# Multiplying the identity into unread PSUM columns ahead of TensorE's long waits

## The chip, the cores and the metric

One Trainium2 chip, one of its NeuronCores, one launch. The metric is the device time of one execution in microseconds. The core has five engines with a queue of instructions each: TensorE (in the profile PE for matmuls, PEld for weight loads), VectorE (DVE), ScalarE (ACT), GpSimd (POOL) and SyncE (SP), which issues the transfers. They meet through semaphores.

## The reference

An audio tower on x of 8 sequences x 375 frames x 128, and a mixture of experts behind it, cut to what matters:

```python
h = relu(batchnorm(conv5(x, W) + b))            # 8 x 371 x 128; mean and variance over all tokens
h = h + ssm(layernorm(h))                       # inner width 256, 16 states, recurrence over the frames
h = h + experts(layernorm(h))                   # 64 experts, hidden 256, the top 42 by router weight

def ssm(x):
    x_in, z = split(x @ in_proj.T)              # 256 and 256
    xc = silu(conv3(x_in) + conv_b)
    delta, B, C = split(xc @ x_proj.T)          # 1, 16 and 16 wide
    delta = softplus(delta @ dt_w.T + dt_b)
    h_t = exp(delta * A) * h_{t-1} + delta * xc * B      # for each of 16 states
    y = (sum over states of h * C + xc * D) * silu(z)
    return layernorm(y) @ out_w.T
```

## The kernel before

Channels lie on the 128 partitions, tokens along the free axis. The inner width of 256 is two halves.

**Opening.** TensorE turns x and the weights over, makes the five-tap convolution of eight sequences in four PSUM banks `conv[0..3]` (columns 0 to 370 of 512), and ScalarE evicts each with its bias (`conv_out`). VectorE takes the moments over all eight, scales, ScalarE rectifies (`normed`). TensorE turns the tower's weights over meanwhile (L1498 to L1507, `out_flipped`). Then the first two sequences go through layer norm and projections outside the loop: mean and `var1` by matmuls with a matrix of ones (L1513, L1516), the input projection with its three taps in 12 float32 records (L1014, after `xn1_ready`), `dbc` (L489), the gate's projection (L1018), `dt0` and `dt1` (L498, a matmul with one row of weights).

**Tower.** `run` walks eight sequences of 16 states. For each state s of sequence b: TensorE spreads B over the partitions (`cast_states`, L667, into `pair`), VectorE multiplies by `dx` (L747) and scans over the frames (L753), GpSimd multiplies by C (`hc`, L765), and TensorE adds the state up with a float32 matmul by `ident` into `ysum` (`sum_states`, L680, two states later: `LAG` = 2). Around this, by the table `WHEN`, stand the pieces of other sequences: half steps `at` = 2s and 2s + 1 of `beside`. Of b - 2 the end of the routing, of b - 1 the layer norms, output projection and router, of b + 1 `dbc`, `dt0`, `dt1` and softplus, of b + 2 the first norm and projections. On each engine the order is the program order. On TensorE it is, where the change acts:

- s = 13: logits of b - 1 (L798, L799; `xn` from GpSimd), cast, sum
- s = 14: cast, sum, `z_in1` of b + 2 (L479; waits for ScalarE's eviction of the bank)
- s = 0 of the next sequence: `dbc` (L489; waits for ScalarE's `xc`), cast, sum of state 14 of the sequence before, then `comb_flip` (L804, three transposes; waits for GpSimd's `cw`), `dt0` (L498; waits for VectorE's `rest`, L588)
- s = 1: cast, sum of state 15; its end releases VectorE's `yb` (L861, shown as released by PEq L684); `dt1`
- s = 3: the mean of the gated sum (L776), which releases VectorE's centering (`cen`, L866).

Sequences are counted from 0; sequence 1 begins near 131 us, 4 near 309 us. A float32 matmul stands in the profile as two records, each with a weight load, a transpose as one. `ysum[1]` is 512 columns wide; the tower uses columns 0 to 370.

**Experts.** Six passes over 495 tokens each: up projection (three f16 matmuls a half, L1097 to L1099), gelu on ScalarE, weighting on VectorE, high and low parts, down projection (L1106 to L1108). The first group is woven with the end of the tower in `tensor_opening`; its first down projection follows two matmuls with the bias of the experts (`tensor_start`, L1113 and L1114), which start the accumulation in `opening_y[0]`, that is `ysum[1]`.

Of the kernel before, what the change touches and what calls it, by code (L numbers as in the profile page):

```python
# [30 lines left out]
P = 128  # L31
SEQS, FRAMES, DIM = 8, 375, 128
# [62 lines left out]
def done(turn):  # L95
    return turn + 1 + BIAS
# [107 lines left out]
def whole(nc, hT, ident, ones_ln, x_hi, x_lo, comb, consts, early, setup, dt_row, tower_in,  # L204
          loaded, first_in, w1, w2, out, begin):
    sems = []
    with ExitStack() as ctx:
# [8 lines left out]
        def bank(name, shape=(P, 512)):  # L216
            return ctx.enter_context(nc.psum_tensor(name, list(shape), F32))
# [11 lines left out]
        DEEP, HC_DEEP, CAST_AHEAD, AHEAD, LAG = 4, 3, 2, 2, 2  # L229
# [75 lines left out]
        ysum = [bank(f"ysum{i}") for i in range(HALVES)]  # L305
# [6 lines left out]
        opening_y = [ysum[1], ysum[0]]  # L312
        flip = [ysum[i][:].rearrange("p (a b) -> p a b", b=P) for i in range(2)]
        conv = [pair[i // 2][:, i % 2 * 512:(i % 2 + 1) * 512] for i in range(4)]
# [11 lines left out]
        def sem(name):  # L326
            sems.append(ctx.enter_context(nc.semaphore(name)))
            return sems[-1]
# [6 lines left out]
        conv_ready, conv_out, stats_ready = sem("conv_ready"), sem("conv_out"), sem("stats_ready")  # L335
# [111 lines left out]
        def hit(at, name, when=WHEN):  # L447

            return at == (name if isinstance(at, str) else when.get(name))
# [31 lines left out]
        def dt_tensor(pe, b, at):  # L481
            if hit(at, "dbc"):
                pe.wait_ge(ev["xc_ready"], done(b))
                pe.wait_ge(ev["raw_ready"], done(4 * b + 3))
                if b == 1:
                    pe.wait_ge(ev["zg_ready"], done(b))
                pe.wait_ge(ev["dtabs_ready"], done(2 * b - 1))
                for h in range(HALVES):
                    last = pe.matmul(pre[:, 0:T], xp_T[:, h, :], xc[b % 3][:, h, :], start=(h == 0), stop=(h == 1))  # L489
                last.then_inc(ev["dbc_ready"], 1)  # L490
            for h in range(HALVES):
                if hit(at, f"dt{h}"):
                    if h == 0:
                        pe.wait_ge(ev["drow_ready"], done(b))
                        pe.wait_ge(ev["rest_ready"], done(b))
                    else:
                        pe.wait_ge(ev["dtabs_ready"], done(2 * b))
                    pe.matmul(pre[:, 0:T], dt_row[0:1, h * P:(h + 1) * P], dbc[0:1, :], start=True, stop=True  # L498
                              ).then_inc(ev["dt_ready"], 1)
# [160 lines left out]
        def cast_states(pe, b, s):  # L660

            q, n = b % 2, NS * b + s
            if s == 0:
                pe.wait_ge(ev["bc_ready"], done(b))
            pe.wait_ge(ev["scan_done"], done(n - 2))
            for h in range(HALVES):
                last = pe.matmul(scan_in(s % 2)[:, h * T:(h + 1) * T], pick[:, s:s + 1].broadcast_to([P, P]), bc[q][:],  # L667
                                 start=True, stop=True)
            last.then_inc(ev["b_cast"], 1)

        def sum_states(pe, b, s):

            n = NS * b + s
            if s == 0:
                pe.wait_ge(ev["y_ready2"], done(b - 1))
                if b == 0:
                    pe.wait_ge(ev["zg_ready"], done(1))
            pe.wait_ge(ev["hc_ready"], done(n))
            for h in range(HALVES):
                last = pe.matmul(ysum[h][:, 0:T], ident[:], hc[n % HC_DEEP][:, h, :], start=(s == 0), stop=(s == NS - 1))  # L680
            last.then_inc(ev["summed"], 1)
            if s == NS - 1:
                pe.wait_ge(ev["summed"], done(n))
                pe.sem_inc(ev["ysum_ready"], 1)  # L684

        def scan_tensor(pe, b, s, beside):
            beside(0)
            if s + CAST_AHEAD < NS:
                cast_states(pe, b, s + CAST_AHEAD)
            elif b + 1 < SEQS:  # L690
                cast_states(pe, b + 1, s + CAST_AHEAD - NS)
            if s >= LAG:
                sum_states(pe, b, s - LAG)
            elif b > 0:
                sum_states(pe, b - 1, s - LAG + NS)
            beside(1)

        def decays(act, b, s):
# [362 lines left out]
        def span(buf, b):  # L1061
            return buf[:, bass.ds(b * WIDE, WIDE)]
# [8 lines left out]
        def wait_split(pe, grp, count):  # L1071

            if grp < EARLY:
                pe.wait_ge(early_lo, SPLITS * grp + count)
            else:
                pe.wait_ge(split_lo, SPLITS * (grp - EARLY) + count)

        def cast_bank(k):

            return pre if k < ONE_CAST else cast[k % 2]  # L1080

        def spread(pe, b, grp, k, bank):

            if isinstance(k, int) and k < ONE_CAST:
                pe.wait_ge(m_ready, done(GROUP * k - 1))
            elif isinstance(k, int) and k == ONE_CAST:
                pe.wait_ge(ev["comb_ready"], done(SEQS - 1))
            else:
                pe.wait_ge(m_ready, done(GROUP * k - GROUP - 1))
            pe.matmul(bank[:, 0:WIDE], sel[:, bass.ds(P * grp, P)], span(comb, b), start=True, stop=True).then_inc(cast_ready, 1)  # L1090

        def up(pe, b, grp, j, n):

            for h in range(HALVES):
                pe.wait_ge(gelu_done, done(2 * (n - 2) + h))
                w_h, w_l = (weight(part, 0, grp, j, h) for part in range(2))
                pe.matmul(up_bank[j % 2][h][:, 0:WIDE], w_h, span(x_hi, b), start=True, stop=False)  # L1097
                pe.matmul(up_bank[j % 2][h][:, 0:WIDE], w_h, span(x_lo, b), start=False, stop=False)  # L1098
                pe.matmul(up_bank[j % 2][h][:, 0:WIDE], w_l, span(x_hi, b), start=False, stop=True).then_inc(up_ready[h], 1)  # L1099
# [11 lines left out]
        def tensor_start(pe, b, into):  # L1111

            pe.matmul(into[:, 0:WIDE], b2_hi[:], span(comb, b), start=True, stop=False)  # L1113
            pe.matmul(into[:, 0:WIDE], b2_lo[:], span(comb, b), start=False, stop=False)  # L1114
# [9 lines left out]
        def tensor_opening(pe):  # L1124

            for k, (grp, p) in enumerate(OPENING):
                for j in range(GROUP):
                    to_k, to_j = (k, j + UP_AHEAD) if j + UP_AHEAD < GROUP else (k + 1, j + UP_AHEAD - GROUP)
                    to_grp, to_p = OPENING[to_k] if to_k < len(OPENING) else (0, 2)
                    if to_j == 0:  # L1130
                        if to_p == 0:
                            wait_split(pe, to_grp, 2)
                        if to_k == 2:
                            pe.wait_ge(ev["xlo_ready"], done(SEQS - 2))
                        if to_k == len(OPENING):
                            pe.wait_ge(ev["xlo_ready"], done(SEQS - 1))
                        if to_k >= ONE_CAST:
                            spread(pe, to_p, to_grp, to_k, cast_bank(to_k))
                    up(pe, to_p, to_grp, to_j, GROUP * to_k + to_j)
                    if to_j == 1 and 0 < to_k < ONE_CAST:  # L1140
                        spread(pe, to_p, to_grp, to_k, cast_bank(to_k))
                    if j == 0 and grp == 0:
                        tensor_start(pe, p, opening_y[p])
                    if p == 0 and j % (GROUP // 2) == 0:
                        wait_split(pe, grp, 3 + j // (GROUP // 2))
                    down(pe, k, grp, j, grp == GROUPS - 1 and j == GROUP - 1, opening_y[p])
                    chains(pe, post_tensor, GROUP * k + j)
                    if k == len(OPENING) - 1 and j == 2:
                        turn_back(pe, 0, opening_y[0])
# [309 lines left out]
        def _(pe):  # L1459
# [24 lines left out]
            for b in range(SEQS):  # L1484
# [4 lines left out]
                for k in range(TAPS):  # L1489
                    last = pe.matmul(conv[b % 4][:, 0:T], wT[:, k, :], xT[:, b * FRAMES + k:b * FRAMES + k + T],  # L1490
                                     start=(k == 0), stop=(k == TAPS - 1))
# [15 lines left out]
                last = pe.transpose(out_bank[:, h * P:(h + 1) * P], out_rows[:, h * P:(h + 1) * P], ident[:])  # L1507
            last.then_inc(out_flipped, 1)

            pe.wait_ge(ones_ready, 1)  # L1510
            for b in range(2):
                pe.wait_ge(normed, b + 1)
                pe.matmul(first_mean[b][:, 0:T], ones_ln[:], tokens(hT, b), start=True, stop=True).then_inc(ev["mean1"], 1)  # L1513
            for b, sq in enumerate((sq1[:], sq_b)):
                pe.wait_ge(ev["sq1_ready"], done(b))
                pe.matmul(first_mean[b][:, 0:T], ones_ln[:], sq, start=True, stop=True).then_inc(ev["var1"], 1)  # L1516
            pe.wait_ge(in_copied, 1)
            pe.wait_ge(ev["xn1_ready"], done(0))
            for h in range(HALVES):
# [7 lines left out]
            for h in range(HALVES):  # L1527
                first_z_in(pe, 0, xn1, h)
            dt_tensor(pe, 0, "dt0")
            dt_tensor(pe, 0, "dt1")  # L1530
            pe.wait_ge(ev["xn1_ready"], done(1))
            pe.wait_ge(bias_ready, 1)
# [219 lines left out]
```

## Time and profile before

| | |
|---|---|
| median of 3 runs | 1565.18 us (1558.37 to 1571.32) |
| the profiled execution | 1571.17 us, span 1569.4 us |
| TensorE busy in the span | 1431.5 us (91%) |
| VectorE, ScalarE, GpSimd busy | 1107.4, 1225.8, 984.5 us |
| mean granted clock of TensorE | 0.955 of 2.4 GHz |

Durations below are of the profiled execution. TensorE's clock has two levels, 2.4 and 1.2 GHz; the profile gives the granted share of the full one over a stretch (`PEclk`), so 0.50 is the lower level throughout. A row of the timeline gives start, duration, engine, line, operation, output and inputs, shape and number of records, and in brackets the engine's idle time before it with what ended it. Matmuls are pipelined: the time of a row includes the way of the last result through the array, so the distance between starts says more of the pace.

### The profile page before, as it was taken

The page shows a single profiled execution, that of the slowest core. Times are in us where ns is not written, and L with a number is a line of the kernel's source. Part 1 is how long each engine was busy: PE and PEld are TensorE (multiplying, and loading weights), DVE is VectorE, ACT ScalarE, POOL GpSimd, SP SyncE. Part 2 cuts the span into 40 slices and gives each one's busy share as a digit, 9 for nine tenths or more (in the row PEclk, how much of TensorE's full clock was granted, in tenths as well). Part 3 has the DMA queues.
Part 4 walks back from the last instruction along what each step waited for, and adds up shares of the span by engine and source line. Part 5 has one row for each costly group of instructions (what it writes and reads, how often), then busy time and mean ns, then how long its engine had stood idle before and what let it go on. Part 6 is the DMA issues. An engine that isn't in the chain of part 4 may idle for free.

```text
span 1569.4 us, 21023 instructions
## 1 busy us (share of the span) xinstructions
PE 1431.5 (91%) x6057; PEld 695.7 (44%) x6057; DVE 1107.4 (71%) x1220; ACT 1225.8 (78%) x1873; POOL 984.5 (63%) x566
## 2 busy tenths in 40 slices
PE   8677798788876888999999999999999999999997
PEld 5333444444433433444444444444444444444443
DVE  1497988988989976799999555555555555555553
ACT  2687786786774578888888888888888888888885
POOL 1067876877967665766667556566556566556564
PEclk9789988987988999999999999999999999999999
DMA  3022121222222200011110000000000000000000
GB/s 91 20 53 69 50 67 48 70 57 51 67 61 56 71 14 27 18 50 55 55 54 28 7 8 1 0 1 7 1 0 1 5 2 0 0 1 7 1 0 8
DMA packets 39569, 46.31 MB, mean 30 GB/s; under 512 B 5836, under 2 KB 37310, under 8 KB 39486
## 3 DMA queue, kind: packets, MB, share of 16 engines
q1 hardware_dynamic: 39486, 45.30, 10.6%
q8 instruction: 41, 0.67, 0.2%
q14 instruction: 42, 0.34, 0.1%
HBM read 43.57 MB, written 1.71 MB: 29 GB/s over the span
## 4 chain that ended last, share of the span: by engine, by line
PE 52%; POOL 21%; issue 17%; DVE 6%; ACT 3%; DMA 1%; POOLq 0%; SPq 0%; DVEq 0%; ACTq 0%
POOL m_lo L1280 11%; PE ysum L1106 7%; PE ysum L1107 7%; PE ysum L1108 7%; PE pair L1097 7%; PE pair L1098 7%; PE pair L1099 7%; POOL hc L765 5%; PE ysum L680 2%; PE pair L1490 2%; DVE hs L753 2%; POOL dt_q L601 1%; POOL rs L417 1%; PE pre L498 1%; DVE pair L747 1%
## 5 line engine op out<-in xcount | busy, mean ns | idle before, releaser
L1280 POOL TENSOR_TENSOR m_lo<-m,m_hi 128x990 f16<-128x990 f32 x288 | 620.3, 2155 | 371.3 <-ACT m_hi L1193 370.4
L1187 ACT ACTIVATE m<-pair,b_T 128x495 f32<-128x495 f32 x768 | 488.2, 673 | 119.8 <-PE pair L1099 119.1
L1193 ACT CAST m_hi<-m 128x990 f16<-128x990 f32 x384 | 387.8, 1010 | 23.0 <-DVE m L1274 22.4
L1274 DVE TENSOR_TENSOR m<-m,pre 128x990 f32<-128x990 f32 x216 | 254.9, 1183 | 177.7 <-ACT m L1187 166.5
L1274 DVE TENSOR_TENSOR m<-m,post 128x990 f32<-128x990 f32 x168 | 198.7, 1184 | 148.8 <-ACT m L1187 148.5
L1106 PE MATMUL ysum<-m_hi,w_all 128*128 128x495 f16 x768 | 287.7, 375 | 12.5 <-POOL m_lo L1280 8.1
L1097 PE MATMUL pair<-x_hi,w_all 128*128 128x495 f16 (+1 forms) x768 | 287.2, 374 | 3.0 <-DVE yb L861 2.3
L1108 PE MATMUL ysum<-m_hi,w_all 128*128 128x495 f16 x768 | 287.0, 374 | 0.0
L1098 PE MATMUL pair<-x_lo,w_all 128*128 128x495 f16 (+1 forms) x768 | 287.0, 374 | 0.0
L1099 PE MATMUL pair<-x_hi,w_all 128*128 128x495 f16 (+1 forms) x768 | 286.8, 373 | 0.0
L1107 PE MATMUL ysum<-m_lo,w_all 128*128 128x495 f16 x768 | 286.5, 373 | 0.0
L765 POOL TENSOR_TENSOR hc<-hs,cs 128x742 f32<-128x742 f32 x128 | 210.4, 1650 | 110.2 <-DVE hs L753 95.6
L753 DVE TENSOR_TENSOR_SCAN hs<-dA,pair 128x742 f32<-128x742 f32 x128 | 217.1, 1696 | 2.8
L680 PE MATMUL ysum<-hc,ident 128*128 128x371 f32 x512 | 207.9, 534 | 1.4 <-issue 0.9
L705 ACT ACTIVATE dA<-delta,a_neg 128x370 f32<-128x370 f32 x256 | 136.9, 592 | 12.4 <-POOL delta L607 8.1
L680 PEld LDWEIGHTS ysum<-hc,ident 128*128 128x128 f32 x512 | 106.6, 216 | 51.3 <-issue 17.8
L747 DVE TENSOR_TENSOR pair<-dx,pair 128x742 f32<-128x742 f32 x128 | 117.7, 919 | 8.0 <-POOL dx L633 6.0
L1106 PEld LDWEIGHTS ysum<-m_hi,w_all 128*128 128x128 f16 (+1 forms) x768 | 75.0, 98 | 106.8 <-issue 17.0
L1097 PEld LDWEIGHTS pair<-x_hi,w_all 128*128 128x128 f16 (+1 forms) x768 | 75.3, 98 | 90.5 <-ACT m L1187 2.8
L1280 DVE TENSOR_TENSOR m_lo<-m,m_hi 128x990 f16<-128x990 f32 x96 | 115.1, 1199 | 0.0
L1099 PEld LDWEIGHTS pair<-x_hi,w_all 128*128 128x128 f16 (+1 forms) x768 | 75.1, 98 | 86.8 <-issue 1.1
L1108 PEld LDWEIGHTS ysum<-m_hi,w_all 128*128 128x128 f16 (+1 forms) x768 | 75.0, 98 | 86.7 <-issue 0.8
(262 smaller groups left out, 1286.4 us busy)
## 6 DMA issues: line engine op xcount, KB each, us to landing
cs<-c_rows SPq DMA_DIRECT2D x128, 185.5 KB, 3.0
stage<-in_L_ffn_w_dram SPq DMA_DIRECT2D x32, 512.0 KB, 3.9
out_dram<-o_rows SPq DMA_DIRECT2D x6, 192.0 KB
rows<-in_x_dram SPq DMA_DIRECT2D x1, 704.0 KB, 7.9
rows<-in_x_dram SPq DMA_DIRECT2D x1, 512.0 KB, 5.9
wrow<-in_L_tok_W_dram SPq DMA_DIRECT2D x1, 320.0 KB, 3.1
out_dram<-o_rows SPq DMA_DIRECT2D x5, 55.5 KB
rows<-in_x_dram SPq DMA_DIRECT2D x1, 256.0 KB, 3.5
```

The source lines that it names most:

```text
L680: last = pe.matmul(ysum[h][:, 0:T], ident[:], hc[n % HC_DEEP][:, h, :], start=(s == 0), stop=(s == NS - 1))
L765: pool.tensor_tensor(hc[n % HC_DEEP][:], hs[n % HC_DEEP][:], over_halves(cs[s % DEEP][:]), ALU.mult).then_inc(ev["hc_ready"], 1)
L1097: pe.matmul(up_bank[j % 2][h][:, 0:WIDE], w_h, span(x_hi, b), start=True, stop=False)
L1098: pe.matmul(up_bank[j % 2][h][:, 0:WIDE], w_h, span(x_lo, b), start=False, stop=False)
L1099: pe.matmul(up_bank[j % 2][h][:, 0:WIDE], w_l, span(x_hi, b), start=False, stop=True).then_inc(up_ready[h], 1)
L1106: pe.matmul(into[:, 0:WIDE], w_h, m_hi[j % BUFS][:, h, :], start=False, stop=False)
L1107: pe.matmul(into[:, 0:WIDE], w_h, m_lo[j % BUFS][:, h, :], start=False, stop=False)
L1108: mm = pe.matmul(into[:, 0:WIDE], w_l, m_hi[j % BUFS][:, h, :], start=False, stop=last and h == HALVES - 1)
L1187: act.activation(m[j % BUFS][:, h, :], up_bank[j % 2][h][:, 0:WIDE], ACT.Gelu, scale=1 / (XSCALE * WSCALE), bias=b1_T[:, bass.ds(BLOCKS * ...
L1193: act.copy(m_hi[j % BUFS][:], m[j % BUFS][:]).then_inc(hi_ready, 1)
L1274: dve.tensor_tensor(m[j % BUFS][:], m[j % BUFS][:], bank[:, 0:WIDE].unsqueeze(1).broadcast_to([P, HALVES, WIDE]), ALU.mult).then_inc(m_rea ...
L1280: eng.tensor_tensor(m_lo[j % BUFS][:], m[j % BUFS][:], m_hi[j % BUFS][:], ALU.subtract).then_inc(lo_ready[LO_ON[j]], 1)
```

## The change

A helper `keep_awake` issues `times` float32 matmuls of `ident` by `ident`, 128 columns each, into columns 384 to 511 of a bank. Nothing reads what they leave: the tower reads columns 0 to 370, and at the first expert `tensor_start` begins the accumulation anew behind them. They increment no semaphore. They stand at

- the opening: 12 before `mean1`, behind a new wait for all eight `conv_out`; 10 between `var1` and the wait for `xn1_ready`; 5 between `dt0` and `dt1`
- each sequence of the tower: 5 at the start of s = 13 (before the logits; in sequence 0 too), 3 before the second half step of s = 14 (before `z_in1`), and from sequence 1 on 9 at the start of s = 0 (before `dbc`) and 5 in its second half (before `comb_flip` and `dt0`)
- the first expert: 8 before `tensor_start`.

That is 8 in sequence 0, 22 in each of seven others and 35 outside, 197 matmuls or 394 records. Nothing is removed or moved.

```diff
+        def keep_awake(pe, bank, times, start=True):
+
+            for _ in range(times):
+                pe.matmul(bank[:, 512 - P:512], ident[:], ident[:], start=start, stop=start)
+
+        AWAKE = {26: 5, 0: 9, 1: 5, 29: 3}
+
         def scan_tensor(pe, b, s, beside):
+            if b > 0 or s > LAG:
+                keep_awake(pe, ysum[1], AWAKE.get(2 * s, 0), False)
             beside(0)
             if s + CAST_AHEAD < NS:
                 cast_states(pe, b, s + CAST_AHEAD)
...
                 sum_states(pe, b - 1, s - LAG + NS)
+            if (b > 0 and s < LAG - 1) or s > LAG:
+                keep_awake(pe, ysum[1], AWAKE.get(2 * s + 1, 0), False)
             beside(1)
...
                     if j == 0 and grp == 0:
+                        if p == 0:
+                            keep_awake(pe, opening_y[p], 8)
                         tensor_start(pe, p, opening_y[p])
...
             last.then_inc(out_flipped, 1)
 
+            pe.wait_ge(conv_out, SEQS)
+            keep_awake(pe, conv[0], 12)
             pe.wait_ge(ones_ready, 1)
...
+            keep_awake(pe, conv[1], 10)
             pe.wait_ge(in_copied, 1)
             pe.wait_ge(ev["xn1_ready"], done(0))
...
             dt_tensor(pe, 0, "dt0")
+            keep_awake(pe, conv[1], 5)
             dt_tensor(pe, 0, "dt1")
```

## Rows read from the trace of the kernel before

**Rows 1.** Stages: length, busy PE, PEld, DVE, ACT, POOL; clock, DMA, GB/s.
```profile
40.70:77.50 36.80, 22.91 (x57) 11.97 (x56) 16.16 (x43) 25.57 (x47) 0.00 (x0) 0.80 0.07 22
...
303.00:365.00 62.00, 50.81 (x156) 27.03 (x156) 54.07 (x80) 45.83 (x86) 46.96 (x32) 0.89 0.23 59
...
630.00:1569.40 939.40, 926.10 (x4416) 430.88 (x4414) 610.32 (x499) 790.70 (x1095) 583.07 (x273) 1.00 0.04 13
```

**Rows 2.** What VectorE waited for, 180 to 455 us (total, times, longest).
```profile
DVE yb L861 <- PEq L684: 12.4, 5, 2.5
DVE top L883 <- PE post L799: 10.2, 5, 2.2
DVE cen L866 <- PE post L776: 9.1, 5, 1.9
```

**Rows 3.** TensorE in time, 299 to 331 us (start, us; last: idle before, releaser).
```profile
299.64 0.43 PE L798 MATMUL post<-rw_neg,xn 128*128 128x64 f32 x2 [1.48 <-POOL xn L623]
300.00 0.43 PE L799 MATMUL post<-rb,ones_row 1*128 1x64 f32 x2
...
307.66 0.89 PE L479 MATMUL pre<-xn,z_T 128*128 128x371 f32 x2 [0.94 <-ACT raw L520]
...
312.54 1.52 PE L489 MATMUL pre<-xc,xp_T 128*128 128x371 f32 x4 [2.42 <-ACT xc L525]
...
317.48 0.55 PE L804 MATMUL post<-ident,cw 128*128 128x128 f32 x3 [1.86 <-POOL cw L941]
318.60 1.57 PE L498 MATMUL pre<-dbc,dt_row 1*128 1x371 f32 x2 [0.58 <-DVE rest L588]
...
320.70 2.68 PE L680 MATMUL ysum<-hc,ident 128*128 128x371 f32 x4
...
329.99 1.41 PE L680 MATMUL ysum<-hc,ident 128*128 128x371 f32 x4
```

**Rows 4.** Busy time and clock of short stretches of that sequence.
```profile
301.40:304.80 3.40, 3.40 (x10) 2.10 (x9) 2.18 (x5) 0.99 (x6) 3.40 (x3) 0.50 0.18 56
308.00:312.50 4.50, 2.12 (x8) 0.93 (x6) 4.07 (x21) 4.47 (x9) 2.42 (x2) 1.00 0.20 44
...
318.50:328.70 10.20, 9.95 (x17) 4.56 (x18) 6.99 (x7) 7.06 (x14) 5.66 (x5) 0.50 0.10 37
```

**Rows 5.** The same work in sequence 1 and in sequence 4, busy and clock.
```profile
137.20:146.60 9.40, 8.92 (x29) 4.32 (x28) 8.46 (x10) 8.91 (x16) 5.89 (x4) 0.98 0.10 26
...
317.90:330.70 12.80, 12.07 (x27) 5.78 (x26) 8.41 (x10) 8.43 (x15) 7.67 (x5) 0.60 0.16 44
```

**Rows 6.** TensorE in time, short float32 records in the opening.
```profile
39.11 0.60 PE L1498 MATMUL pre<-ident,tap_rows 128*128 128x128 f32 x4
39.55 0.38 PE L1498 MATMUL post<-ident,tap_rows 128*128 128x128 f32 x2
...
57.22 0.50 PE L1523 MATMUL ysum<-vec,out_T 128*128 128x1 f32 x4
```

**Rows 7.** TensorE, then ScalarE, in time, the rest of the opening.
```profile
43.82 1.49 PE L1513 MATMUL pair<-hT,ones_ln 128*128 128x371 f32 x4 [3.06 <-ACT hT L1596]
...
51.18 6.20 PE L1014 MATMUL pair<-xn,in_T 128*128 128x371 f32 x12 [2.42 <-DVE xn L1009]
...
55.27 0.57 ACT L1023 ACTIVATE xc<-pair,vec 128x371 f32<-128x371 f32 x1
57.42 0.57 ACT L1023 ACTIVATE xc<-pair,vec 128x371 f32<-128x371 f32 x1 [1.58 <-PE pair L1014]
```

**Rows 8.** TensorE, then VectorE, in time, sequence 1.
```profile
138.45 0.89 PE L498 MATMUL pre<-dbc,dt_row 1*128 1x371 f32 x2
...
141.14 1.11 DVE L861 SCALAR_TENSOR_TENSOR yb<-xc,vec,ysum 128x371 f32<-128x371 f32 x2 [0.83 <-PEq L684]
```

**Rows 9.** TensorE in time, the first expert.
```profile
550.90 0.62 PE L1114 MATMUL ysum<-comb,b_lo 128*128 128x495 f16 x1
553.09 0.57 PE L1106 MATMUL ysum<-m_hi,w_all 128*128 128x495 f16 x1 [1.56 <-DVE m_lo L1280]
```

## The prediction

> **What bounds the kernel now.** I read the clock by stretch first. The last 940 us, the expert passes, run at the full clock (2.4 GHz) with TensorE busy 926 of 939 us [rows 1]; nothing in the diff touches them except their first expert. The opening and the tower are different: 0.80 and 0.89 of the clock, so TensorE spends part of each at 1.2 GHz, while it isn't the busiest engine there: in one sequence of the tower VectorE is busy 54 of 62 us, TensorE 51 [rows 1]. So a slower TensorE costs only where VectorE waits for it. The waits of VectorE come next [rows 2]: over 275 us of tower it waited 12.4 us for the sum over states (`yb`, 5 times 2.5), 10.2 us for the logits (5 times 2.0) and 9.1 us for the mean of `post` (5 times 1.8). Almost nothing else keeps it idle. These waits are what a faster TensorE could give back.
>
> Then the order of work in one sequence [rows 3] beside its clock [rows 4]. Two stretches are slow. Stretch A: TensorE waits 1.48 us for `xn`, does the short logits matmuls, and falls to half clock at 301.4 for one spell. Stretch B: it waits for `cw` (1.86 us), does three transposes, waits 0.58 us, and falls at 318.5, at the moment at which `dt0` starts; it stays at half clock for 10.2 us, through `dt0`, two sums (each 2.68 us; 1.41 at full clock later in this view), `dt1` and most of the mean. VectorE's waits for `yb` and for the mean lie inside B.
>
> What B costs is in the trace twice. Sequence 1 does the same nine VectorE instructions, from `rest` to the centering, at 0.98 of the clock in 9.4 us; sequence 4 does them at 0.60 in 12.8 us [rows 5]. That is 3.4 us. Sequence 1 still waited 0.83 us before `yb` [rows 8] because its `dt0` came late behind a slow sum; without that some 8.8 us are left. So B at full clock is worth 3.4 to 4.0 us a sequence. I take 3.9.
>
> **The change, part by part.**
>
> One fill: a float32 matmul of 128 columns, two records with two weight loads. No row has it. From below: transposes, records of 128 columns with a load each, start at 39.11 and, four on, at 39.55, so 0.11 us apart; four plain float32 records of one column take 0.50 us with the tail of the last, so hardly less: the load sets the pace [rows 6]. Two records: 0.22 us. From above: logits calls, also two records with two loads, start 0.36 us apart [rows 3], though they alternate between 128-row and one-row weights. I take 0.22, as the transposes have the fill's shape. At half clock twice that, 0.44.
>
> Stretch A, 5 fills before the logits: 1.1 us inside a wait of 1.48. Hidden. At 0.36 it is 1.8 and the logits come 0.3 us late. The 3 fills before `z_in1` cost 0.66 us inside a wait of 0.94. If the clock holds, the last logits record and the cast behind it shrink, and VectorE gets `top` and the next product 0.6 us sooner (part of the 2.0 in rows 2).
>
> Stretch B, 9 fills before `dbc`: 2.0 us inside a wait of 2.42; hidden, 0.9 late at the upper price. 5 fills before `comb_flip`: 1.1 us inside 1.86. Hidden at either price.
>
> Do they hold the clock? After A's fills 0.4 us of idling is left before the logits. After B's, TensorE still has about 0.8 us idle, 0.5 us of transposes, 0.6 idle and `dt0`, which uses one row of the array. Rows 4 show a wait that did not lower the clock: the 2.42 us before `dbc`, with matmuls around it (2.1 us busy in 4.5). The thin stretch left in B is some 2.9 us with little in it, a bit longer than this one and shorter than the 3.9 that fell each time. So I count half. When it falls it falls later, by up to 1.5 us, behind `dt0` instead of on it, and the sum for `yb` is partly done by then; I give that 2 us, half of the whole. B is then worth 0.5 x 3.9 + 0.5 x 2 = 3.0 us, in five sequences 15 us. A, held somewhat more than half the time, 0.4 us x 5 = 2 us.
>
> The Trainium skill speaks against this step: TensorE: Matmul & The Clock Gate, section "Why this matters for your kernels", warns only of idle gaps longer than any one wait in rows 3. By that rule the clock would not fall in such waits, the fills would have nothing to keep, and only their costs would be left. The trace disagrees: it fell after a wait of 1.48 us (rows 4).
>
> The opening. 12 fills, 2.6 us, in the 3.06 us before `mean1`; the added wait on `conv_out` holds everything behind it on TensorE, but `mean1` needs `normed`, which comes after the same eight evictions, so it ends nothing later. 10 fills, 2.2 us, in the 2.42 us before the first input projection. Its 12 records now take 6.2 us at 0.64 of the clock; at the 0.31 us a record that full speed gives (1.41 for four, tail included, rows 3) 3.8, so 2.4 less. Evicting that projection is on the path: ScalarE waited 1.58 us for it [rows 7] and, being held by its own queue till then, gains no more than that here; the first var1 at full clock makes everything behind it, ScalarE's queue too, 0.9 us earlier. Together 1.6 + 0.9 = 2.5 us. The bounds are 0 and 3.3. 5 fills before `dt1`: 1.1 us in a longer wait for ScalarE. Hidden.
>
> Sequence 1 has no `comb_flip`, and `dt0` starts there right behind a sum, without a wait [rows 8]. Its 5 fills are plain delay: 1.1 us late, and `yb`, for which VectorE already waits, is late by as much. +1.1, upper bound 2.2 (half clock). Its 9 fills vanish in a wait several times as long, which lowers the clock anyway.
>
> Sequences 0, 6 and 7 have fills where TensorE waits for VectorE's scans or not at all; VectorE doesn't wait for it there, so up to 1 us of lateness is absorbed. Counted 0, bounds 0 and +2.
>
> First expert: the clock has fallen where the 8 fills would start, at the two bias matmuls [rows 9]. At half clock they take 3.5 us where 1.56 us are free, so the first down projection is 2 us late; but they let the clock return one spell earlier, and a dozen matmuls of 495 columns (0.62 us each there, tail included; 495 columns alone are 0.41 at 1.2 GHz and 0.21 at 2.4) then run at full clock, which gives back 12 x 0.2 = 2.4 us. Counted 0, bounds -1 and +2.
>
> Sum: -15 - 2 - 2.5 + 1.1 = -18.4 us. From the span of 1569.4 us: 1551.0. That execution took 1571.17 us, the median of the three runs is 1565.18; from the median the same saving gives 1546.8, so 1547 us, 1.2% faster.
>
> **The rivals.**
> 1. The fills hold the clock in A and B each time. 5 x (3.9 + 0.6) + 2.5 - 1.1 = 23.9 us: 1541 us. For it: B's remaining thin stretch is close to one that held. Against: `dt0` and `dt1` fill one row only, and the clock stayed low for 10.2 us though TensorE was busy 9.95 of them [rows 4].
> 2. No change: the clock falls as before in A and B, since the idle left next to logits and one-row work is enough; only the opening pays. 2.5 - 1.1, at most 5: 1560 to 1565 us. The skill's gap rule would give a result here too: costs alone, +1.1 us, 1566; the rows speak so clearly against it that it has 0.02.
> 3. Slower: fills run at half clock, because the clock has already fallen or because products with the identity don't keep it up. Then 5 fills cost 2.2 us against 1.48 before the logits, +0.7 each time straight onto VectorE's `top`; 5 before `comb_flip` +0.4; 9 before `dbc` 4.0 against 2.42, +1.6. Five sequences: 13.5 us. With the opening (12 and 10 fills, +2.2 and +2.0) and sequence 1 (+2.2) some 20 us: 1585 us. It decides once a fill costs over 0.3 us in A or 0.27 in front of `dbc`. Against it: sums over states also multiply by `ident`, and TensorE stays at full clock through them.
>
> **How the numbers follow.** Chances: the forecast (clock held in part, 11 to 21 us saved) 0.42; rival 1 0.22; rival 2 0.27, with 0.02 of it for the gap rule; rival 3 0.09. What a measurement of this kernel can tell from no change is about 1%, 15.7 us. Faster by more than that: all of rival 1 and three quarters of the forecast, 0.53. Slower by more: rival 3 at its full size, 0.06. The rest, 0.41, is the same. The range must reach rival 1 with the upper saving in the opening (1538) and most of rival 2 (1565).
>
> **What the profile after would show.** Held: the clock of a tower sequence at 0.95 or more, `dt0` 0.9 us, each sum 1.4, VectorE's waits for `yb` and mean under 0.5 us, a sequence of 57 us instead of 62. Late fall: half-clock spells that begin behind `dt0`. Fill price: start-to-start 0.22. Opening: first input projection under 4.5 us. Wrong if the fills stand 0.36 or 0.44 apart, if `dbc` starts where the last fill ends, or if another engine (ScalarE, GpSimd) takes the place of TensorE in VectorE's waits.

## The result: 0.8% faster, and much steadier

The changed kernel takes 1551.21 us in the median of 22 runs (1549.44 to 1552.88). The kernel before, timed beside it in 22 runs, takes 1567.18 us (1549.45 to 1572.61). The medians are 1.0% apart. Over all runs the averages are 1563.6 and 1551.0 us, 0.8% apart, and the ratio of the times is 0.9922, with an interval of 0.9897 to 0.9948. The forecast was 1547 us, with a range that had to reach from 1538 to 1565.

The two spreads say more than the ratio. The kernel before has two groups of times: six of its runs took 1549 to 1554 us, eleven 1569 to 1573, and five lie between. The changed one stays within 3.5 us, at the low end, so it is faster than the high group and no faster than the low one. The profile of before that the prediction worked from took 1571.17 us, an execution of the high group. In the last three comparisons below (e9_no_tail, e11_no_expert, e10_double) the ratios leave out three of the 11 runs of before, of 1571.1 to 1571.4 us, as slow, though their mean clock of 0.954 to 0.955 is that of the rest of the high group; with them these ratios would be 0.2% lower.

The profiled execution after (1551.22 us), the head of its page:

```profile
span 1549.3 us, 21811 instructions
...
PE 1444.4 (93%) x6451; PEld 728.4 (47%) x6451; DVE 1111.5 (72%) x1220; ACT 1225.9 (79%) x1873; POOL 985.0 (64%) x566
```

TensorE is busy 13 us more than before, in a span 20 us shorter. Its mean granted clock went from 0.955 to 0.979. The kernel's lines have moved by 11 to 15; L689 is the matmul of `keep_awake`. Next, sequences 1, 2, 3, 5 and 7 of the tower, each from its first product on VectorE to the next one's (the last to `yb`), and all behind it, after (columns as in rows 1):

```profile
127.30:183.90 56.60, 48.95 (x176) 28.13 (x177) 51.34 (x58) 44.30 (x82) 43.84 (x30) 0.94 0.22 58
183.90:243.60 59.70, 52.20 (x198) 30.56 (x197) 54.34 (x81) 44.79 (x85) 46.22 (x32) 0.93 0.26 61
243.60:301.00 57.40, 52.46 (x203) 31.23 (x202) 54.12 (x80) 44.87 (x85) 46.34 (x32) 0.95 0.26 63
...
358.40:417.40 59.00, 50.97 (x199) 29.94 (x198) 54.39 (x81) 45.64 (x85) 46.72 (x32) 0.96 0.24 62
...
473.00:530.20 57.20, 47.17 (x197) 27.08 (x195) 55.27 (x100) 29.01 (x59) 37.49 (x26) 1.00 0.25 62
530.20:1549.30 1019.10, 995.32 (x4723) 463.39 (x4723) 667.44 (x577) 857.18 (x1192) 629.72 (x296) 0.99 0.04 13
```

and the same stretches before:

```profile
130.60:186.60 56.00, 47.50 (x148) 25.88 (x149) 50.52 (x57) 44.19 (x82) 43.76 (x29) 0.88 0.23 58
186.60:247.80 61.20, 50.81 (x159) 27.23 (x158) 53.73 (x80) 44.80 (x85) 46.23 (x32) 0.89 0.24 60
247.80:309.30 61.50, 50.71 (x157) 27.02 (x156) 53.91 (x80) 44.98 (x85) 46.37 (x32) 0.89 0.21 59
...
370.80:432.20 61.40, 51.84 (x157) 27.80 (x156) 53.62 (x80) 45.55 (x85) 46.62 (x32) 0.86 0.26 59
...
491.90:548.10 56.20, 45.27 (x154) 23.03 (x152) 54.22 (x99) 28.86 (x58) 37.41 (x26) 0.93 0.26 63
548.10:1569.40 1021.30, 994.78 (x4707) 461.74 (x4707) 667.44 (x577) 856.82 (x1192) 629.41 (x296) 0.99 0.04 13
```

Sequences 2, 3 and 5 are 1.5, 4.1 and 2.4 us shorter (4 and 6, not shown, 4.1 and 4.1), at a clock of 0.93 to 0.98 instead of 0.86 to 0.89. Sequence 0 (not shown) is 1.1 us shorter, sequence 1 is 0.6 us longer and sequence 7 1.0 us; the rest is 2.2 us shorter. What VectorE waited for in 275 us of tower after, beside [rows 2]:

```profile
DVE top L894 <- PE post L810: 8.3, 5, 1.7
DVE yb L872 <- PEq L684: 3.7, 5, 1.7
...
DVE cen L877 <- PE post L787: 1.5, 1, 1.5
```

12.4 us for `yb` have become 3.7, 9.1 for the mean 1.5. The logits' wait shrank only from 10.2 to 8.3; how much of the rest is the logits' own work was not taken apart.

The opening on TensorE, after, beside [rows 7]:

```profile
40.39 2.84 PE L689 MATMUL pair<-ident 128*128 128x128 f32 x24
43.63 1.49 PE L1528 MATMUL pair<-hT,ones_ln 128*128 128x371 f32 x4 [0.39 <-ACT hT L1613]
...
47.08 2.39 PE L689 MATMUL pair<-ident 128*128 128x128 f32 x20
50.27 3.98 PE L1025 MATMUL pair<-xn,in_T 128*128 128x371 f32 x12 [0.80 <-DVE xn L1020]
```

24 records of fill take 2.84 us and 20 take 2.39, so a record costs 0.11 and a fill 0.225 us, as the transposes of [rows 6] said. The 12 records of the first input projection take 3.98 us instead of 6.20. VectorE's first product of the scan starts at 75.44 us instead of 77.56. Of these 2.1 us 0.2 come from ahead of the first fill: the transposes that start at 39.11 in [rows 6] start at 38.91 here.

Sequence 2 is the worst of those after. Its TensorE:

```profile
184.72 2.17 PE L689 MATMUL ysum<-ident 128*128 128x128 f32 x18
187.30 1.52 PE L489 MATMUL pre<-xc,xp_T 128*128 128x371 f32 x4 [0.41 <-ACT xc L525]
...
190.21 1.27 PE L689 MATMUL ysum<-ident 128*128 128x128 f32 x10
192.02 0.55 PE L815 MATMUL post<-ident,cw 128*128 128x128 f32 x3 [0.53 <-POOL cw L952]
193.14 0.86 PE L498 MATMUL pre<-dbc,dt_row 1*128 1x371 f32 x2 [0.58 <-DVE rest L588]
...
194.26 2.43 PE L680 MATMUL ysum<-hc,ident 128*128 128x371 f32 x4
196.84 1.57 PE L498 MATMUL pre<-dbc,dt_row 1*128 1x371 f32 x2
...
202.94 1.41 PE L680 MATMUL ysum<-hc,ident 128*128 128x371 f32 x4
```

The fills stand in the waits (9 before `dbc`, 0.41 us of waiting left; 5 before `comb_flip`, 0.53 left), `dt0` takes 0.86 us at full clock, and then, in the sum behind it (2.43 us; 1.41 at 202.94), the clock has fallen after all. In [rows 3] it had fallen at `dt0`.

The sequences that came out 4.1 us shorter have half-clock spells too, but elsewhere. At the turn from sequence 2 to 3:

```profile
242.11 1.47 PE L479 MATMUL pre<-xn,z_T 128*128 128x371 f32 x2 [1.89 <-ACT raw L520]
...
244.00 2.26 PE L680 MATMUL ysum<-hc,ident 128*128 128x371 f32 x4
...
248.10 1.41 PE L489 MATMUL pre<-xc,xp_T 128*128 128x371 f32 x4
```

Behind its 3 fills TensorE still waits 1.89 us for `raw` here, and the clock falls at `z_in1` (1.47 us; 0.89 in [rows 3]) and is back before `dbc`, which starts where the last fill ends. VectorE waits for none of this, and the work behind `dt0` then runs at full clock. The same happens at the turn from 5 to 6 (415.93 us); at the turn from 3 to 4 the clock is low from 293.5 to 297 us, right behind the logits. So in none of the three is it a clock that never falls; how much of the gain is owed to the place of the fall, and how much to the fills behind it, this one execution doesn't tell.

### The profile page after: what moved, and what is told of

Same layout as the page of the kernel before. It is cut to its first block, busy times and chain, and to the rows that moved or that the text cites. A ratio compares the mean times of both kernels' runs of the same rounds, so it can differ in the third digit from the quotient of the medians.

```text
span 1549.3 us, 21811 instructions
## 1 busy us (share of the span) xinstructions
PE 1444.4 (93%) x6451; PEld 728.4 (47%) x6451; DVE 1111.5 (72%) x1220; ACT 1225.9 (79%) x1873; POOL 985.0 (64%) x566
## 4 chain that ended last, share of the span: by engine, by line
PE 50%; POOL 24%; issue 17%; DVE 5%; ACT 3%; DMA 1%; POOLq 0%; SPq 0%; DVEq 0%; ACTq 0%
POOL m_lo L1293 12%; PE ysum L1117 7%; PE ysum L1118 7%; PE ysum L1119 7%; PE pair L1108 7%; PE pair L1110 7%; PE pair L1109 7%; POOL hc L776 7%; PE pair L1503 2%; DVE hs L764 1%; POOL rs L417 1%; POOL dt_q L601 1%; PE ysum L680 1%; POOL yb L637 1%; PE post L787 1%
## 5 line engine op out<-in xcount | busy, mean ns | idle before, releaser
L680 PE MATMUL ysum<-hc,ident 128*128 128x371 f32 x512 | 192.5, 501 | 1.4 <-issue 0.9
L680 PEld LDWEIGHTS ysum<-hc,ident 128*128 128x128 f32 x512 | 98.4, 201 | 46.3 <-issue 8.6
```

## The experiments

Every kernel ran with the kernel before on the same chip, 12 runs where no other number is given.

**The kernel before again.**

> The kernel before, unchanged, to see its own spread with the granted clock of each run. Its times so far lie in two groups, near 1551 and near 1570 us, with some between. Theory (the place at which TensorE's clock falls is a matter of where a run starts against the clock's own rhythm): the runs near 1570 have a mean clock near 0.955, those near 1551 one of 0.97 or more, and the median ratio to the kernel before is 1.00. Rival (something other than the clock, transfers for one): fast and slow runs show the same clock.

Median 1568.04 us (1552.98 to 1571.72), ratio 0.9991 (0.9948 to 1.0034). Each run with its mean clock: the six of 1570 to 1572 us have 0.953 to 0.956, the three at 1553 have 0.969 to 0.970, 1558 has 0.966, 1565.7 has 0.962. The 35 runs of before beside them line up the same way (1549.23 at 0.971, 1562 at 0.960, 1567 to 1572 at 0.953 to 0.956). The same program, the same data: time and mean clock go together. What picks the group no run here shows: nothing was measured of what differs between the starts. Nor was an execution of before of the low group profiled.

**The opening alone.**

```diff
-        AWAKE = {26: 5, 0: 9, 1: 5, 29: 3}
+        AWAKE = {}
...
-                        if p == 0:
-                            keep_awake(pe, opening_y[p], 8)
```

> The change's 27 fills in the opening alone, none in the tower or at the first expert. Theory: the first input projection drops from 6.2 to about 4 us and the first scan starts 2 us earlier; the tower stays as before, so the spread of the kernel before stays (1549 to 1571 us) and the median falls by about 2 us, unless the shift moves the runs between the groups. Rival (the opening decides, since all later work starts on it): the spread is gone and the median is that of the full change, 1551 us.

Median 1550.28 us, but 1546.61 to 1568.57: seven runs of 1550.3 or less (clock 0.971 to 0.974), five of 1561 to 1569 (0.958 to 0.960). Ratio 0.9947 (0.9901 to 0.9993). The theory is right that the spread stays; the median is the one that the rival named, but the rival's narrow spread is not there. Seven of 12 runs are in the low group, against seven of 35 of before beside them (1549.2 to 1556.1), and this low group has its median at 1548.1, 5 us under that of before, 1553.0. In the profiled execution the scan starts at 74.66 us, 2.9 us sooner, and sequence 0 is 1.1 us shorter, as in the change; in e8_thin, with the same fills in the opening, that sequence takes 53.0 us as before, so the 1.1 us vary from one execution to another. That the earlier start brought more runs into the low group fits the counts; it was not shown otherwise. Its profiled execution (span 1545.4 us) is of the low group and shows how a tower without one fill can be as short as the change's. Sequence 3 on TensorE:

```profile
243.86 2.28 PE L489 MATMUL pre<-xc,xp_T 128*128 128x371 f32 x4 [2.42 <-ACT xc L525]
...
249.70 0.86 PE L498 MATMUL pre<-dbc,dt_row 1*128 1x371 f32 x2 [0.58 <-DVE rest L588]
...
250.81 1.42 PE L680 MATMUL ysum<-hc,ident 128*128 128x371 f32 x4
```

and VectorE's waits in 260 us of its tower:

```profile
DVE top L894 <- PE post L810: 8.5, 4, 2.6
...
DVE yb L872 <- PEq L684: 1.1, 5, 0.2
```

The wait before `dbc` is the same 2.42 us as in [rows 3], and the clock is at its lower level at 243.86 (2.28 us for `dbc`; 1.52 before). But the spell ends before `dt0`, which takes 0.86 us, and VectorE waits only 1.1 us for `yb` in five sequences instead of 12.4. The sequence takes 57.6 us, so what `dbc`, its cast and the sum behind it were late is nearly all taken up. The clock still falls, and where it falls it costs next to nothing.

**The fills of states 13 and 14 alone, and those of state 0 alone.**

Both leave out the fills of the opening and of the first expert. The first:

```diff
-        AWAKE = {26: 5, 0: 9, 1: 5, 29: 3}
+        AWAKE = {26: 5, 29: 3}
```

> Only the 5 fills before the logits and the 3 before z_in1 in each sequence. Theory: the half-clock spell at the logits becomes rarer, worth 0.4 us a sequence, and the longer one behind dt0 stays: 1562 to 1566 us in the slow group, two groups still. Rival (keeping the clock there is what keeps it for the rest of the sequence): the half-clock spells behind dt0 go too and the time is near 1553 us.

The second:

```diff
-        AWAKE = {26: 5, 0: 9, 1: 5, 29: 3}
+        AWAKE = {0: 9, 1: 5}
```

> Only the 9 fills before dbc and the 5 before comb_flip and dt0, from sequence 1 on. Theory: this is where most of the gain is, 3 us a sequence in five sequences against a slow run of the kernel before: 1553 to 1557 us and a narrow spread. Rival (the gain is spread evenly over the fills): 1560 us or more.

Of the first the median is 1569.95 us (1553.66 to 1572.38), ratio 0.9994 (0.9954 to 1.0035). Two groups as before, and the high one still at 1570 to 1572 us, not at the 1562 to 1566 expected, though its mean clock is 0.959 to 0.962 instead of 0.955. Sequence 2, as long as before (sequence 3 too, 61.5 us):

```profile
186.30:247.50 61.20, 52.26 (x173) 28.95 (x172) 54.35 (x81) 44.80 (x85) 46.22 (x32) 0.89 0.24 59
```

VectorE did get the logits sooner: it waits 1.6 us for them (6.5 in four times) instead of 2.0, and 12.4 and 9.1 us for `yb` and the mean as before. But the 0.4 us are gone two instructions later. Before, then here (the whole trace is 0.3 us earlier at this point):

```profile
303.96 0.52 DVE L890 SCALAR_TENSOR_TENSOR srec<-wrec 128x3 f32<-128x3 f32 x1
302.83 1.62 POOL L765 TENSOR_TENSOR hc<-hs,cs 128x742 f32<-128x742 f32 x1
```

```profile
303.20 0.92 DVE L901 SCALAR_TENSOR_TENSOR srec<-wrec 128x3 f32<-128x3 f32 x1
302.47 1.62 POOL L776 TENSOR_TENSOR hc<-hs,cs 128x742 f32<-128x742 f32 x1
```

`srec` starts 0.8 us sooner and takes 0.4 longer; in both it ends within 0.05 us of GpSimd's `hc`, and `qn` behind it starts 0.36 us sooner, no more than the whole trace. Why the two end together was not looked into. So the fills at the logits gained time on VectorE that it couldn't use.

Of the second, 1556.23 us (1553.70 to 1562.49), ratio 0.9955 (0.9919 to 0.9991). No run of the high group is left; two of its sequences:

```profile
244.50:302.00 57.50, 49.57 (x186) 28.36 (x185) 54.46 (x81) 45.04 (x85) 46.44 (x32) 0.97 0.26 64
302.00:360.80 58.80, 50.38 (x184) 28.78 (x183) 53.76 (x80) 45.38 (x85) 46.36 (x32) 0.94 0.24 61
```

57.5 and 58.8 us against 61.5. These fills alone give the tower's gain, as the theory said. Sequence 1 is the exception: 58.1 us for 56.0, with 2.8 us of waiting for `yb`.

**The same time of TensorE with an almost empty array.**

```diff
-                pe.matmul(bank[:, 512 - P:512], ident[:], ident[:], start=start, stop=start)
+                pe.matmul(bank[:, 512 - P:512], ident[0:1, :], ident[0:1, :], start=start, stop=start)
```

> All 197 fills at their places, but each multiplies one row of the identity by one row, so TensorE is held as long and the array is nearly empty. Theory (the fills work by keeping the clock up, and work of one row doesn't): the clock and the two groups of times of the kernel before come back, near 1553 and 1570 us, median 1565 or more. Rival (what counts is that TensorE's instructions keep coming): as the full change, 1551 us with a narrow spread.

Median 1568.04 us (1561.72 to 1578.99), ratio 1.0046 (1.0001 to 1.0091). TensorE's fills in the opening, and the mean behind them:

```profile
39.87 2.94 PE L689 MATMUL pair<-ident 1*128 1x128 f32 x24
43.01 2.22 PE L1528 MATMUL pair<-hT,ones_ln 128*128 128x371 f32 x4 [0.20 <-ACT hT L1613]
```

24 records in 2.94 us, as long as full ones, and `mean1` behind them partly at the lower clock (2.22 us; 1.49 after). Before, with TensorE idle in that place, `mean1` took 1.49 us as well, and the clock fell behind it (1.60 us for the first call at 45.92; 0.89 after). So one-row work held it no better than idling. The slowest of the four tower sequences looked at takes 63.1 us at a clock of 0.86:

```profile
304.60:367.70 63.10, 58.93 (x205) 33.75 (x205) 54.90 (x81) 45.42 (x85) 46.31 (x32) 0.86 0.24 59
```

So the fills work through the clock, and work of one row does not hold it, though TensorE is busy just as long. Without that effect they only cost: the two groups of before don't come back, the runs are spread from 1562 to 1579 us, and the slowest is 7 us above any of before. This is the size of rival 3, 0.5% in the mean and not 1.3%.

**The change without the five fills in sequence 1.**

```diff
-            if (b > 0 and s < LAG - 1) or s > LAG:
+            if (b > 1 and s < LAG - 1) or s > LAG:
```

> The change without the 5 fills in sequence 1 that stand where TensorE had no wait. Theory: their delay is on the way to yb, so dt0 comes 1.1 us earlier and the median falls by about 1 us, to 1550 us. Rival (VectorE's wait there has other causes, or the sequences behind give it back): 1551.2 us, unchanged.

Median 1547.91 us (1545.57 to 1551.88), ratio 0.9901 (0.9862 to 0.9940). 3.3 us less than the change, three times what the theory said, though it was measured on another occasion; sequence 1 itself is 0.9 us shorter (55.7 for 56.6). The rest came from the sequence behind it, 57.2 us for 59.7, in one execution: where the clock falls there has moved too. The 0.9 us fits the fills' 1.1; how much of the other 2.4 is theirs on the average stays open.

**The opening and state 0, nothing else.**

```diff
-        AWAKE = {26: 5, 0: 9, 1: 5, 29: 3}
+        AWAKE = {0: 9, 1: 5}
...
-                        if p == 0:
-                            keep_awake(pe, opening_y[p], 8)
```

> Fills in the opening and before dbc and comb_flip; none before the logits, before z_in1 or at the first expert. Theory: the two groups together give all of the change's gain, 1550 to 1552 us with a spread under 5 us. Rival (each place carries its part): 1554 us or more, since the logits then fall to half clock each time.

Median 1550.96 us (1548.48 to 1564.91), ratio 0.9947 (0.9905 to 0.9989). The median is that of the full change; three of 12 runs are above 1555. The expected spread of under 5 us missed. The fills of states 13 and 14 and of the first expert add nothing to the median, and go with the narrow spread.

**Two more fills in the thin stretch.** On top of e6_no_seq1:

```diff
                     if h == 0:
+                        if b > 2:
+                            keep_awake(pe, ysum[1], 2, False)
                         pe.wait_ge(ev["drow_ready"], done(b))
```

> As e6_no_seq1, with 2 more fills between comb_flip and dt0 from sequence 2 on, in the thin stretch that the change leaves. Theory (the clock still falls in that stretch in some sequences, sequences 2 and 5 of the profiled run among them, and each fall costs 1.5 to 2 us): sequences all near 57.4 us and 1546 to 1548 us. Rival (0.4 us of fills are late against rest and delay dt0, or the falls come from elsewhere): 1550 us or more.

Median 1545.58 us (1544.62 to 1547.55, 6 runs), mean clock 0.985 to 0.986, ratio 0.9895 (0.9835 to 0.9954). Sequences 2 and 4:

```profile
184.10:241.40 57.30, 52.68 (x207) 31.76 (x206) 54.13 (x80) 44.67 (x85) 46.14 (x32) 0.95 0.26 64
...
298.90:356.30 57.40, 49.63 (x204) 29.86 (x203) 54.31 (x81) 45.45 (x85) 46.41 (x32) 1.00 0.25 63
```

Sequences 2 to 5 take 57.3 to 57.5 us, 4 and 5 at 1.00: here the clock is held throughout. The two fills make 2.3 us against e6_no_seq1, measured beside it; the whole is 5.6 us under the change. With e11_no_expert below it is the best version that was run.

**e8_thin less the fills of states 13 and 14 in sequences 0 and 7, and less those at the first expert.**

```diff
-            if b > 0 or s > LAG:
+            if (b > 0 and s == 0) or (0 < b < SEQS - 1 and s > LAG):
...
-            if (b > 1 and s < LAG - 1) or s > LAG:
+            if (b > 1 and s < LAG - 1) or (0 < b < SEQS - 1 and s > LAG):
```

> As e8_thin, without the fills of states 13 and 14 in sequences 0 and 7, where TensorE had no wait before the logits. Theory: sequence 7 goes back from 57.2 to 56.3 us, 0.9 us less, nothing lost elsewhere: 1544.7 us. Rival (they held the clock for the first expert and the b = 0 to 1 boundary): 1545.6 us or more.

And, on top of e8_thin alone:

```diff
-                        if p == 0:
-                            keep_awake(pe, opening_y[p], 8)
```

> As e8_thin, without the 8 fills at the first expert. Theory (what they cost at half clock the earlier return gives back): within 0.7 us of e8_thin, 1545 to 1546.3 us. Rival (they save 2 us, as the last stage of the full change was 2 us shorter than before): 1547.5 us.

The first: 1547.00 us (1545.79 to 1549.05, 6 runs), ratio 0.9928 (0.9879 to 0.9977). Sequence 7 gets its 1.0 us back, and what follows is longer than the 1019.2 us of e8_thin:

```profile
470.60:526.80 56.20, 46.78 (x180) 26.73 (x179) 54.22 (x100) 28.86 (x58) 37.41 (x26) 0.97 0.24 64
526.80:1547.30 1020.50, 996.81 (x4723) 465.89 (x4723) 667.36 (x577) 856.76 (x1192) 629.43 (x296) 0.99 0.04 13
```

The first expert's fills in it and, below, in e8_thin:

```profile
527.96 0.38 PE L1110 MATMUL pair<-x_hi,w_all 128*128 128x495 f16 x1 [2.24 <-DVE yb L874]
...
529.63 3.19 PE L691 MATMUL ysum<-ident 128*128 128x128 f32 x16
```

```profile
527.66 0.38 PE L1110 MATMUL pair<-x_hi,w_all 128*128 128x495 f16 x1 [1.38 <-DVE yb L874]
...
528.93 1.95 PE L691 MATMUL ysum<-ident 128*128 128x128 f32 x16
```

Without the late fills TensorE waits 2.24 us for `yb` instead of 1.38, the clock falls there, and the 16 records take 3.19 us instead of 1.95. So 1.0 us saved, 1.3 lost; on the median 1.4 us worse, and 1.3 worse than e11_no_expert, which was measured beside it. The rival holds for the first expert; the turn from sequence 0 to 1 was not taken apart.

The second: 1545.75 us (1544.12 to 1548.36, 6 runs), ratio 0.9919 (0.9870 to 0.9968), the same as e8_thin, and its last stage takes 1019.2 us as well. The 8 fills at the first expert bring nothing and cost nothing.

**Twice the fills in the tower.**

```diff
-        AWAKE = {26: 5, 0: 9, 1: 5, 29: 3}
+        AWAKE = {26: 10, 0: 18, 1: 10, 29: 6}
```

> The change with twice the fills in the tower (10, 18, 10 and 6), the opening and first expert as they are. Theory: a fill is 0.22 us at full clock; 10 before the logits are 0.7 us more than the wait, 18 before dbc 1.5 more, 10 before comb_flip 0.3 more, and the clock stays full: about 1.5 us a sequence late, less what the steadier clock gives, in all 1558 to 1563 us. Rival (what is late at dbc is taken up by slack behind it, and a steadier clock pays for the rest): 1553 us or less.

Median 1555.18 us (1554.65 to 1556.03, 4 runs), mean clock 0.988 to 0.991, ratio 0.9979 (0.9917 to 1.0041). A sequence, and its fills before the logits (289.49), `dbc` (301.48) and `comb_flip` (308.31):

```profile
242.30:300.90 58.60, 53.98 (x246) 34.38 (x245) 54.02 (x81) 44.83 (x85) 46.47 (x32) 1.00 0.26 62
```

```profile
289.49 2.40 PE L689 MATMUL ysum<-ident 128*128 128x128 f32 x20
...
301.48 4.18 PE L689 MATMUL ysum<-ident 128*128 128x128 f32 x36
...
308.31 2.39 PE L689 MATMUL ysum<-ident 128*128 128x128 f32 x20
```

No wait is left ahead of the logits or of `dbc`. The 36 records take 4.18 us, 1.8 more than the 2.42 us that were free, and yet the sequence is only 1.1 us longer than in e8_thin, at the full clock throughout. Both expectations missed: 0.7 us at the logits and 1.5 to 1.8 at `dbc` would be over 2 us in full. VectorE's waits say where the 1.1 us are: it waits 1.3 us for `yb` in this sequence, against 0.2 in e8_thin, and 2.0 for the logits against 1.6, where e3_logits had shown that 0.4 us can be without effect. So it is most likely the fills of state 0 that are late, and part of their lateness is taken up ahead of `yb`. The median is 4 us above the change, in spite of the best clock of all.

## Why the prediction was right, and where it was off

**What bounds the tower: right.** In 275 us of tower VectorE's waits fell by 8.7 us for `yb`, 7.6 for the mean, 1.9 for the logits and 1.5 for the cast, and sequences 2 to 6 by 16.2 us. `yb` and the mean together make up that gain.

**The worth of stretch B, 3.4 to 4.0 us, from one sequence of before that had run it at full clock: right.** Sequences 3, 4 and 6 came out 4.1 us shorter. Taken exactly, the sum of the prediction gives more than it says: 9.4 less the wait of 0.83 us is 8.6 and not 8.8, so the upper value is 4.2.

**Stretch A, 0.4 us a sequence: not there.** The fills at the logits alone (e3_logits) shorten VectorE's wait by that much, and no sequence; VectorE loses it again beside GpSimd's `hc`. In the sum, B's 4.1 instead of 3.9 covers for part of it.

**Half held, half late: right in the sum, and in part by luck.** Sequences 2 and 5 fell late and gained 1.5 and 2.4, as the 2 us said. Sequences 3, 4 and 6 had the full clock where VectorE waits, but two of them after a spell ahead of `dbc`, at `z_in1`, that the prediction didn't have. There `dbc` started where the last fill ended, which it had named as a sign of being wrong; it cost nothing. Sequences 2 to 6 together are 16.2 us shorter against 17 forecast. That state 0's fills make this gain is shown by e4_dbc, and that the clock can be held all the way by e8_thin: 57.3 to 57.5 us each.

**The fill's price, 0.22 us: right,** measured 0.225. **The opening, 2.5 us:** 1.9 measured, with 0.2 more from ahead of it. **Sequence 1, +1.1:** 0.6 in the profile, 0.9 by e6_no_seq1. **Sequence 0, counted 0:** 1.1 us shorter in this execution, but as in e2_opening and not in e8_thin, so not by the fills.

**First expert, 0: right for another reason.** The prediction had the clock already fallen there, 3.5 us for the fills, a down projection 2 us late and 2.4 us given back. After the change the clock was full when they came, and the 16 records took 1.95 us. Leaving them out changes nothing (e11_no_expert). That costs and gains would cancel was luck.

**Sequence 7, counted 0: wrong in its parts.** Its fills are not absorbed, they cost 1.0 us; but they hold the clock over the turn to the experts, which gives 1.3 us back by e9_no_tail, of the 2.2 us by which what follows is shorter in the profile. I had looked at VectorE's waits in that sequence and not at the order behind it.

**The sum against its own execution was near, the step to the median was not.** 1569.4 - 18.4 gave a span of 1551.0; the profile after has 1549.3, and what was missed on either side partly cancels: opening -2.1, sequence 0 -1.1, sequence 1 +0.6, sequences 2 to 6 -16.2, sequence 7 +1.0 and the rest -2.2, together some 20 us. Then I took the same 18.4 us from the median of three runs, 1565.18, and said 1546.8, 4.4 us too low. The saving isn't a constant. The runs of before at 1549 to 1554 us had nothing like 18 us to save: the change takes 1551. That they lack the very waits that the fills remove is likely and not shown, as none of them was profiled; e2_opening shows a tower of that kind, its clock falling where nobody waits. The forecast should have been the profiled execution less its saving, 1571.2 - 18.4 = 1552.8, for every run; measured 1551.2. The first three times, 1558 to 1571 us, were a spread of 0.8% that I left unexplained, and it was the very thing that the change acts on. So the mean saving is 0.8% and not 1.2%. That 1547 came as near as it did rests in part on which three runs of before had been drawn.

**Rival 3's condition was tested** by e5_one_row: it takes fills that don't hold the clock, and then it is 0.5% slower, not 1.3, less than the sum of its lateness, as in e10_double. The rule on idle gaps that the prediction takes from the Trainium skill (TensorE: Matmul & The Clock Gate, "Why this matters for your kernels") is not enough here: the clock fell after a wait of 1.48 us [rows 3].

## What to carry to other kernels

Before a saving is put on a median, look at the spread: a single-core kernel whose runs differ by over a per cent, with the mean clock differing too, has stretches in which TensorE's clock differs from run to run, and a profile shows one draw. Ask of each half-clock spell whether another engine waits there, and whether that engine can use the time. Here the 14 matmuls a sequence ahead of `dbc` and `comb_flip`, each inside a wait that was there, gave the tower's gain. The opening gave 2 to 3 us, and with it alone more runs fell into the low group; the fills at the logits and at the first expert gave nothing to the median. Size a fill to the wait, and use full rows: twice as many were 4 us slower, and one-row fills lost everything.

## What the runs showed of the hardware

The kernel before has two groups of times, near 1553 and near 1570 us, with mean clocks of 0.969 and 0.955, data and program the same. Time and mean clock go together over its runs, and the same nine VectorE instructions take 9.4 us beside a TensorE at 0.98 of its clock and 12.8 us beside one at 0.60 [rows 5]. With the opening's fills, by which the tower starts 2 to 3 us earlier, seven of 12 runs were in the low group, against seven of 35. Why a pattern keeps itself up over several sequences, of 61.2 to 61.5 us each in the profile of before and of 57.3 to 59.0 in that of e2_opening, was not settled.

Float32 matmuls with one row of weights do not hold the clock at its upper level, with TensorE as busy as by full ones (`mean1` behind them 2.22 us instead of 1.49); the same kind of work, `dt0` and `dt1`, stands in the stretch that stayed at half clock for 10.2 us [rows 4], though what part they have in that was not separated.
